# Key rows of the last two blocks made from the nucleus and the old keys, with part of the next logits ahead of them

### What is the reference?

```python
def _adj_from_feats(Xa, W1, W2, W3):
    Q, K = Xa @ W1, Xa @ W3
    logits = Q @ W2 @ K.T                      # 2048 x 2048
    ...                                        # keep the largest probabilities of each row up to 0.9
    return jax.nn.softmax(masked, axis=1)
for s in range(2):
    A = _adj_from_feats(Xa, W1, W2, W3)
    Xf = R @ Xf
    Xa = A @ Xa
    Z = Z + (Xf @ U1s[s] + Xa @ U2s[s])
```

### Which lines change?

For blocks 14 and 15 the keys and queries are no longer made from the new features. In the round of block 14 TensorE turns the old keys and queries (32 transposes in four groups), and ScalarE moves them to a freed exponential buffer. The nucleus of block 14, and later that of 15, is multiplied with them (`key_products`, 16 matmuls), ScalarE scales the result, TensorE turns it (`turn_keys`), and ScalarE writes it in its place. Three banks of block 16's logits are issued inside the product of block 14, and the fourth when the keys of block 15 are there; VectorE takes the maximum in two parts. The feature product of block 15, both sums of blocks 14 and 15, and what ScalarE does for them come after the first logits, between and behind the logits of blocks 17 and 18. Block 15's turned nucleus goes to a buffer of its own. The features of block 15 are stored after the load of the R product's features has been issued.

```diff
@@ -1313,6 +1313,19 @@
+    old_keys = Es[1].rearrange("p (t a) -> p t a", t=T)
+    key_rows = Es[2][:, 0:2 * 2 * W2N].rearrange("p (u a) -> p u a", u=2)
+    last_AT = Es[3].rearrange("p (t n) -> p t n", t=T)
+    AT_of = lambda g: last_AT if g == END else AT
+    part_max = small[:, 51:52]
+    keys_made, rows_moved = sem("old_keys_and_products"), sem("old_keys_and_products_moved")
+    PART = NG + 3
+    rows_made = lambda g: NG + 1 + 3 * (g - (END - 1))
+    keys_turned = lambda g: rows_made(g) + 1
     aside = lambda g: g % T >= T - 4 and not T - 2 <= g < T
     zbank = lambda g: core.bank(g % T - (T - 4)) if aside(g) else mbank
     xaT = lambda g: last_xaT if g == END else hT[:, 0]
@@ -1366,12 +1379,12 @@
                 if i < END:
                     store_xf(i)
             store_xa(END - 1)
-            store_xa(END)
             load_adj(T)
             store_xf(END)
             for u in range(2):
                 sp.wait_ge(xf_stored[u], 16 * T // 2)
             sp.dma_start(XF[:, :, :], xf_dram.rearrange("t p d -> p t d")).then_inc(f_in, 16)
+            store_xa(END)
             sp.wait_ge(m_done, T)
             sp.wait_ge(y_begun, 16)
             for c in range(QUARTERS):
@@ -1428,14 +1441,42 @@
             def logits(g):
                 if g:
                     pe.wait_ge(e_ready, g)
-                if g == T:
-                    pe.wait_ge(kq_moved, T)
-                    pe.wait_ge(z_moved, END - 1)
+                logits_of(g, range(N // BANK)).then_inc(l_done, 1)
+            def logits_of(g, banks):
                 i = g % T
-                for c in range(N // BANK):
+                for c in banks:
                     last = nc.tensor.matmul(core.bank(c), KQ[half_of(g), 1, i * P:(i + 1) * P],
                                             KQ[half_of(g), 0, c * BANK:(c + 1) * BANK], start=True, stop=True)
-                last.then_inc(l_done, 1)
+                return last
+            def turn_old_keys(n):
+                pe.wait_ge(e_ready, T)
+                if n >= 2:
+                    pe.wait_ge(rows_moved, n - 1)
+                for c in range(G):
+                    at = (n * G + c) * P
+                    for s_ in range(2):
+                        last = nc.tensor.transpose(core.bank(2 + n % 2)[:, c * P + s_ * W2N:c * P + (s_ + 1) * W2N],
+                                                   KQ[0:64, s_, at:at + P], m.ident[0:64, 0:64])
+                last.then_inc(keys_made, 1)
+            def key_products(g):
+                u = g - (END - 1)
+                pe.wait_ge(t_moved, g * NG + NG)
+                pe.wait_ge(rows_moved, NG)
+                if u:
+                    pe.wait_ge(kq_moved, END)
+                accumulate(nc, core.bank(3)[:, u * P:(u + 1) * P], [(AT_of(g)[:, jt], old_keys[:, jt]) for jt in range(T)]) \
+                    .then_inc(keys_made, 1)
+            def turn_keys(g):
+                u = g - (END - 1)
+                pe.wait_ge(rows_moved, NG + u + 1)
+                for s_ in range(2):
+                    last = nc.tensor.matmul(core.bank(3)[64:128, 2 * P + s_ * P:2 * P + (s_ + 1) * P],
+                                            key_rows[:, u, s_ * W2N:(s_ + 1) * W2N], m.ident[:, :], start=True, stop=True)
+                last.then_inc(keys_made, 1)
             def r_product(g, first, last):
                 if first == 0:
@@ -1487,18 +1528,20 @@
                     last.then_inc(t_done, 1)
                     Begun.groups += 1
-            def a_product(g):
-                pe.wait_ge(t_moved, g * NG + NG)
-                if Begun.products:
-                    pe.wait_ge(xa_ready, Begun.products)
-                if Begun.sums:
-                    pe.wait_ge(z_moved, Begun.sums)
-                for jt in range(T):
+            def a_product(g, first=0, behind=T):
+                if first == 0:
+                    pe.wait_ge(t_moved, g * NG + NG)
+                    if Begun.products:
+                        pe.wait_ge(xa_ready, Begun.products)
+                    if Begun.sums:
+                        pe.wait_ge(z_moved, Begun.sums)
+                for jt in range(first, behind):
                     if g == T and jt % TC == 0:
                         pe.wait_ge(x_in[jt // TC], 16)
-                    last = nc.tensor.matmul(mbank, AT[:, jt], XA[:, jt], start=(jt == 0), stop=(jt == T - 1))
-                last.then_inc(m_done, 1)
-                Begun.products += 1
+                    last = nc.tensor.matmul(mbank, AT_of(g)[:, jt], XA[:, jt], start=(jt == 0), stop=(jt == T - 1))
+                if behind == T:
+                    last.then_inc(m_done, 1)
+                    Begun.products += 1
             def post_turn(g, half):
                 pe.wait_ge((xa_ready, xf_ready)[half], g + 1)
@@ -1544,6 +1587,9 @@
                 if i + 3 < T:
                     logits(g + 3)
                 r_product(g, 0, 6)
+                if g == END - 1:
+                    turn_old_keys(0)
+                    turn_old_keys(1)
                 if i >= BEHIND:
                     post_turn(j, 0)
                     post_turn(j, 1)
@@ -1552,6 +1598,9 @@
                     if g < T:
                         post_keys(j)
                     post_sum(j)
+                if g == END - 1:
+                    turn_old_keys(2)
+                    turn_old_keys(3)
                 if i >= 1:
                     turn(g - 1, (0, 1))
                 r_product(g, 12, 14)
@@ -1581,28 +1630,34 @@
             turn(END - 1, (2, 3))
             r_product(END, 4, 5)
             post_keys(END - 2)
-            a_product(END - 1)
+            key_products(END - 1)
+            a_product(END - 1, 0, 4)
+            turn_keys(END - 1)
+            a_product(END - 1, 4, 12)
+            pe.wait_ge(z_moved, END - 1)
+            pe.wait_ge(kq_moved, END - 1)
+            logits_of(T, range(3)).then_inc(keys_made, 1)
+            a_product(END - 1, 12)
+            turn(END, (0, 1))
+            r_product(END, 5, 6)
+            turn(END, (2, 3))
+            r_product(END, 6, 7)
+            key_products(END)
+            r_product(END, 7, 8)
+            turn_keys(END)
+            r_product(END, 8, 9)
+            pe.wait_ge(kq_moved, T)
+            logits_of(T, [3]).then_inc(l_done, 1)
+            r_product(END, 9, T)
             post_turn(END - 1, 0)
             post_turn(END - 1, 1)
-            r_product(END, 5, 7)
-            turn(END, (0, 1))
-            r_product(END, 7, 8)
-            turn(END, (2, 3))
-            r_product(END, 8, 9)
-            post_keys(END - 1)
-            a_product(END)
-            r_product(END, 9, 11)
+            logits(T + 1)
+            a_product(END, 0, 8)
+            logits(T + 2)
+            a_product(END, 8)
+            post_sum(END - 1)
             post_turn(END, 0)
-            r_product(END, 11, 12)
-            post_keys(END)
-            r_product(END, 12, 13)
-            logits(T)
-            r_product(END, 13, T)
-            post_sum(END - 1, 0, 2)
-            logits(T + 1)
-            post_sum(END - 1, 2)
             post_turn(END, 1)
-            logits(T + 2)
             post_sum(END)
             for g in range(T, T + END):
                 round_of(g)
@@ -1638,6 +1693,14 @@
             def rowmax(g):
                 u = g % SLOTS
+                if g == T:
+                    dve.wait_ge(keys_made, PART)
+                    n = own.put(nc.vector.tensor_reduce(part_max, core.bank(0, 3), AX.X, ALU.max, negate=True))
+                    dve.wait_ge(l_done, g + 1)
+                    n = own.put(nc.vector.tensor_reduce(nmax[u], core.bank(3), AX.X, ALU.max, negate=True))
+                    own.wait(n)
+                    nc.vector.tensor_tensor(nmax[u], nmax[u], part_max, ALU.min).then_inc(nmax_ready, 1)
+                    return
                 dve.wait_ge(l_done, g + 1)
                 nc.vector.tensor_reduce(nmax[u], lbank, AX.X, ALU.max, negate=True).then_inc(nmax_ready, 1)
@@ -1803,10 +1866,12 @@
                 nc.scalar.activation(xf_tile(g), rbank, ACT.Copy, scale=m.rdeg[:, g % T:g % T + 1]).then_inc(xf_ready, 1)
             def move_turned(g, n):
-                if g:
+                if g == END:
+                    act.wait_ge(taken, g + 1)
+                elif g:
                     act.wait_ge(m_done, g)
                 act.wait_ge(t_done, g * NG + n + 1)
-                nc.scalar.activation(AT[:, n * G:(n + 1) * G, :],
+                nc.scalar.activation(AT_of(g)[:, n * G:(n + 1) * G, :],
                                      core.bank(4 + n % 2).rearrange("p (c n) -> p c n", c=G), ACT.Copy) \
                     .then_inc(t_moved, 1)
@@ -1848,6 +1913,26 @@
                 act.wait_ge(kq_done, g + 1)
                 nc.scalar.activation(KQ[64:128, :, g * P:(g + 1) * P],
                                      core.bank(5)[64:128, 0:2 * P].rearrange("p (s n) -> p s n", s=2), ACT.Copy) \
```

(41 more changed lines are left out.)

### What did one profiled run look like?

The page is one execution under the profiler, slowest core; times in us unless marked ns, Lnnn a source line. Parts: engine busy times, 40 slices in busy tenths (PEclk is TensorE's granted clock), DMA queues, the critical chain, the costliest instruction groups (busy, mean ns, idle before and its releaser), DMA issues. The chain is left out here.

```text
span 3431.4 us, 38948 instructions
## 1 busy us (share of the span) xinstructions
PE 3136.9 (91%) x14464; PEld 1311.8 (38%) x14520; DVE 2631.3 (77%) x3670; ACT 2129.8 (62%) x2277; POOL 508.6 (15%) x274
## 2 busy tenths in 40 slices
PE   7899999987799999896999999999999998899988
PEld 3322222343344444442444444444444444322223
DVE  4699999788999999959999999762333333488884
ACT  2577777667899999538999998331111112477762
POOL 1166676410000000000000000000000000011100
PEclk9999999997899999997999999999999999999999
DMA  6101000443122222241111111311111115000101
GB/s 165 39 25 37 28 33 37 136 56 104 25 31 34 31 31 31 31 138 40 31 31 31 31 31 31 94 63 37 36 60 46 46 34 104 26 26 25 67 25 49
DMA packets 120452, 169.72 MB, mean 49 GB/s; under 512 B 38697, under 2 KB 72361, under 8 KB 114921
## 3 DMA queue, kind: packets, MB, share of 16 engines
q1 hardware_dynamic: 75776, 130.26, 11.2%
q0 software_dynamic: 44544, 37.75, 8.0%
HBM read 158.10 MB, written 39.26 MB: 58 GB/s over the span
## 5 line engine op out<-in xcount | busy, mean ns | idle before, releaser
L217 PE MATMUL banks<-arena 128*128 128x512 f32 (+4 forms) x2480 | 905.0, 517 | 53.3 <-DVE arena L489 13.5
L691 PE MATMUL banks<-arena 128*32 128x512 f32 x7168 | 809.1, 598 | 57.7 <-DVE arena L562 45.9
L1665 DVE SCALAR_TENSOR_TENSOR arena<-arena 128x2048 bf16<-128x2048 f32 x272 | 641.9, 2360 | 1.1
L217 PEld LDWEIGHTS banks<-arena 128*128 128x128 f32 (+3 forms) x2480 | 397.0, 175 | 510.1 <-issue 465.6
L1789 ACT ACTIVATE arena<-arena 128x2048 uint8<-128x2048 f32 x240 | 480.5, 2002 | 113.2 <-DVE arena L1683 74.5
L1794 ACT ACTIVATE arena<-arena 128x2048 int8<-128x2048 f32 x240 | 479.0, 1996 | 0.0
L1499 PE MATMUL banks<-arena 128*128 128x512 f32 x1024 | 448.5, 596 | 21.8 <-ACT arena L1809 21.8
L691 PEld LDWEIGHTS banks<-arena 128*32 128x32 f32 x7168 | 206.5, 110 | 625.8 <-issue 383.1
L426 ACT ACTIVATE banks<-arena 128x1024 f32<-128x1024 f32 x330 | 369.1, 1119 | 123.4 <-DVE arena L562 119.8
L1450 PE MATMUL banks<-arena 128*128 128x512 bf16 (+1 forms) x1248 | 412.9, 477 | 3.6 <-issue 2.4
L562 DVE SCALAR_TENSOR_TENSOR arena<-banks,arena 128x1024 f32<-128x1024 f32 x330 | 388.1, 1217 | 12.4
(11 more groups left out here) (179 smaller groups left out, 2684.2 us busy)
## 6 DMA issues: line engine op xcount, KB each, us to landing
arena<-adjT POOLq DMA_DIRECT2D x48, 512.0 KB, 14.2
arena<-c SPq DMA_DIRECT2D x24, 1024.0 KB, 4.7
arena<-adjT SPq DMA_DIRECT2D x16, 1024.0 KB, 6.6
arena<-adj SPq DMA_DIRECT2D x16, 1024.0 KB, 5.1
arena<-x SPq DMA_DIRECT2D x12, 1024.0 KB, 9.5
y<-arena POOLq DMA_DIRECT2D x32, 256.0 KB, 4.1
x<-L_beta SPq DMA_DIRECT2D x16, 256.0 KB, 5.5
x<-arena POOLq DMA_DIRECT2D x16, 256.0 KB, 4.1
```

Of the source, the lines that this page charges most:

```text
L217: last = nc.tensor.matmul(out, lhsT, rhs, start=(n == 0), stop=(n == len(pairs) - 1))
L691: last = nc.tensor.matmul(sums(par, b)[i * Q:(i + 1) * Q, :], Vs[:, par, jt, b * Q:(b + 1) * Q], tile_[:, i * BANK:(i + 1) * BANK], start= ...
L1665: return own.put(nc.vector.scalar_tensor_tensor(masked[:, :], Es[u][:, :], tables[u][:, PLUS, h:h + 1], Es[u][:, :], ALU.is_gt, ALU.mult, ...
```

### How fast was the old version?

| what | value |
|---|---|
| median of three runs | 3438.18 us (3437.71 to 3438.73) |
| profiled execution, its own time | 3433.15 us |
| span of its trace | 3431.4 us |
| TensorE (PE) busy | 3136.9 us, 91% |
| VectorE (DVE) busy | 2631.3 us, 77% |
| ScalarE (ACT) busy | 2129.8 us, 62% |
| VectorE idle ahead of the row maxima (L1642), 32 of them | 36.8 us |

### What happened to the run time?

Change in run time: +0.15%.

The changed kernel takes 3441.74 us (median; 3437.0 to 3445.92), the kernel before, timed beside it, 3435.69 us (3432.41 to 3439.08). The ratio is 1.0015 with a 95% interval of 1.0008 to 1.0022: 2.7 to 7.6 us slower. The profiled execution took 3440.39 us.

The account below looks back on a forecast made before the run. TensorE was taken to bound the join and VectorE what follows. About 16 us gained at block 16's exponentials, less 10 given back in the next round, left net 6 to 7 us: 3431.5 us, range 3424 to 3438.

Parts of the forecast that it names:

- what bounds the join: Join of the two steps: TensorE sets the pace, VectorE idles 31.5 us, then VectorE is nearly always busy.
- the gain: At the join: block 15's 14.0 us product leaves the path, so block 16's exponentials end about 16 us sooner.
- the key product: In the chain to block 16's logits: 2.0 us counted for block 14's key product, 1.9 for block 15's.
- turning the old keys: Ahead of the join: with its moves on ScalarE it should delay the chain by 2.8 us, to 1492.4.
- the give-back: Second step's first round: block 19's logits wait behind deferred sums; VectorE loses about 9 us, 1 more at block 18.
- the term of 10 us: Second step's first round: all behind ScalarE's fourth pass until block 19's logits end, put at 10 us.
- the 42 us: Block 19's logits, put at 42 us after block 16's exponentials; VectorE wants them at 32.6.
- the 1 us more for block 18: Second step's first round: VectorE loses 1 us at block 18, beside about 9 for block 19's logits.
- The strongest way to slower: Second step's first round: deferred products at lower clock, VectorE loses over 20 us, about 3443 us; slower had chance 0.09.

### Why was the prediction wrong?

The measured time is outside the forecast range and on the other side: 3431.5 us was forecast, with 3424 to 3438, and 3441.74 measured, 0.15% slower (0.08 to 0.22). The forecast was taken off the 3438.18 us of three executions; beside the changed kernel the kernel before took 3435.69 us, so what was forecast as 6.7 us saved was measured as 6 lost.

**The main cause.** The expected gain at the join, the passage from the first nucleus step to the second, was won and given back within one round. VectorE started the second step 14.0 us sooner, and then waited 12.94 us for the logits of block 19, which stood in TensorE's queue behind the sums of blocks 14 and 15 that the change had moved there. With the maxima of blocks 17 and 18, 16.3 us were lost, 2.1 regained, and the two steps were 0.3 us longer than before (795.3 and 795.4 us from VectorE's writing of block 13's nucleus to that of block 31's, with all changed code in between, in two traces; 795.0 and 794.6 before). With block 19's logits alone put ahead of the sums this stretch fell to 788.9 us. With ScalarE's move of block 16's R product put behind its passes as well it fell to 784.9, and the kernel took 3428.21 us beside 3435.11 (ratio 0.9981, 0.9971 to 0.9990). The amount of work is the same in all three, so it is the order of the queues that cost these 10.4 us. Of the 14.0 won another 3.9 stayed lost, nearly all of it in 3.5 us of waits at the maxima of blocks 17 and 18, which neither reordering touches. That the time is above the kernel before, and not level with it, comes from outside the two steps: the part behind them is 2.4 to 3.6 us longer, beginning with a fall of TensorE's clock at the head of the last layer.

**Right: what bounds the join.** The prediction held that TensorE sets the pace there and that one feature product leaves the path. VectorE's idle time of 31.5 us ahead of the first maximum became waits of 4.1 and 12.0 us, and the exponentials of block 16 ended sooner. It also held that VectorE paces what follows: behind the round in which the gain was lost most nuclei follow each other at 41.5 us in both kernels.

**A little too large: the gain.** The forecast was 16 us, the trace shows 14.0. The term that was mis-sized is the key product: 1.9 to 2.0 us were counted for each of the two, and the one of block 15 took 3.84, that of block 14 about as much (5.70 us together with block 13's keys, which take 1.9), 3.8 us more for both. Part of this was hidden by luck: turning the old keys was counted with 2.8 us of delay and brought 1.1 when it was added alone. The row it was read from, x16 in 1.93 us, is eight calls, since a call of 32-bit data stands as two matmuls in the trace; the key product has 16 calls and stands as x32. The Trainium skill's "FP8 and Floating Point Precision", under "TensorE Precision Notes", gives four passes through the array for a true FP32 product. The trace agrees: 16 calls of 128x512 f32 take 14.0 us, 0.875 us each, and 21 calls of 128x512 bf16 take 4.77 us, 0.23 us each, about a quarter.

**Right in place, too small in size: the give-back, which is the step that turned the sign.** The prediction named the wait at block 19's logits and its reason, the sums that wait for ScalarE. It put the end of these logits at 42 us after block 16's exponentials, 32 for ScalarE's fourth pass of the round and 10 for all behind it, and the loss at 9 us. They ended 49.0 us after the exponentials (1550.02 less 1501.07). The fourth pass ended 35.5 us after them, as VectorE, whose thresholds it serves, had by then lost 3.3 us at the maxima of blocks 17 and 18 where 1 was forecast. And the term of 10 us was mis-sized: it took 13.5, that is 2.7 us until TensorE could begin the sum of block 15 (0.99 of it a wait for the sum of block 14), 7.1 for that sum and 3.7 for the logits; the last two alone make 10.8. So 16.3 us were lost instead of 10. In the forecast the loss follows from the 42 us alone (42 less the 32.6 at which the maximum stood in the kernel before), so the 1 us more for block 18 was counted twice. The first of the two sums took 8.80 us instead of 7.13, after TensorE had idled for 3.69 us and with a granted clock of 0.81 of full speed; but one sum had taken 8.74 us in the kernel before as well.

**Not foreseen: the last layer.** The prediction took everything outside the join as unchanged. In both traces of the changed kernel the part behind the join is longer than in both of the kernel before, 1248.1 and 1246.9 us against 1244.5 twice. Its first sign is a group of matmuls of the last layer, which takes 5.29 us instead of 3.59, 1.7 us of the difference, with TensorE's granted clock at 0.72 instead of 1.00. With the 0.3 us of the two nucleus steps this makes 2.7 to 3.9 of the measured 2.7 to 7.6 us. The remainder may lie ahead of the join, where block 0's nucleus came at 847.2 and 849.5 us in the changed kernel and at 843.8 and 850.3 in the kernel before; two traces of each cannot tell whether the changed kernel is there more often on the slow side. Why the fall in the last layer comes is open. The turning of the old keys added alone to the kernel before had it (1247.3 us), as had the changed kernel with one reordering (1247.0); two unused semaphores did not (1244.5), and the changed kernel with both reorderings, which has all the new instructions, did not in its one trace (1244.3). These are single traces, taken on two chips, and all three from one chip had the fall and none of the three from the other. So a link to the changed code is neither shown nor excluded.

**The other side.** The strongest way to slower was put as over 20 us lost in that round with the deferred products at the lower clock, and 3443 us. The time came close to that, by luck and another road: one of the sums was touched by the lower clock, the other was not (7.13 us), block 20's logits took 7.19 us as they had before, and 16.3 us were lost.

### What carries over to other kernels?

Work that is moved off a critical path does not vanish from its queue: list what stands behind it in the same engine and when each consumer wants it. Here the deferred sums stood ahead of logits with no slack to spare, and two changes of order turned 0.3 us lost in the two steps into 10.1 us gained. Size such work by calls and types, not by the counts of the trace alone, and compare stretches between the same two instructions before a difference of a few us is put down to an edit.

### What was not expected of the hardware?

The stretch from block 13 to block 31 repeats to 0.5 us between traces of the same kernel, while its place in the span moves by 6.5 us (843.8 and 850.3 us for block 0 in the kernel before). Where the two traces part, matmuls ran at the lower level of the clock in the layers ahead: from 660 to 680 us, for one, the granted clock is 1.00 in the first and 0.83 in the second. And the fall at the head of the last layer goes with little: in four of the eight traces TensorE idled for 2.81 to 2.86 us there and the next group of matmuls took 3.59 us, in the other four for 2.93 to 3.07 us and it took 5.29 us. The two kinds part still earlier. An earlier group of the same layer, of eight matmul records behind an idle time of 5.9 us and 3.1 us of smaller matmuls, took 5.15 to 5.21 us in the first four and 4.95 to 5.08 in the others. Whether the length of the idle time, the point at which it began, or something else decided, no run here tells apart.
